# Graph kernel on Trainium2: the first add of the expert combine and a bias move to GpSimd, and the work between two attention layers starts with a group of two tiles

## The diff under test

Between the expert layer and the first attention layer, the scaled add of the first expert's result, one instruction on VectorE, becomes two on GpSimd: the result is scaled in its buffer, then added to X; VectorE waits for it tile by tile and adds the second result. Between the attention layers the work is cut in six groups (2, 3, 5, 5, 5, 5 tiles); the denominators of the first two tiles are inverted first, the others behind the division of the first group; GpSimd adds the bias and then clears the group's accumulators; VectorE divides three groups before the first ELU, and ScalarE takes its exponentials two groups ahead. In the last stage only a wait count and the arguments of a helper change.

```diff
--- before.py
+++ after.py
@@ -1342,17 +1342,26 @@
             dve_down(MT - 1)
 
 
+        HALF0 = 2
+
+        def pool_combine():
+            for g in range(NGR):
+                y = YB[g % 2]
+                for i0, i1 in ((0, 2), (2, GT)) if g == 0 else ((0, GT),):
+                    pool.wait_ge(*((d_c2, 32) if i1 == 2 else (d_cb[g % 2], 32 * (g // 2 + 1))))
+                    for n in range(i0, i1):
+                        i = g * GT + n
+                        v = pl.put(pool.tensor_scalar(y[:, 0, n], y[:, 0, n], m8[:, i, 0:1], None, ALU.mult))
+                        pool.wait_ge(pl.sem, v)
+                        pool.tensor_tensor(X[:, i, :], X[:, i, :], y[:, 0, n], ALU.add).then_inc(ru_ok, 1)
+
         def dve_combine(g):
             y = YB[g % 2]
             for i0, i1 in ((0, 2), (2, GT)) if g == 0 else ((0, GT),):
                 vec.wait_ge(*((d_c2, 32) if i1 == 2 else (d_cb[g % 2], 32 * (g // 2 + 1))))
-                half = []
                 for n in range(i0, i1):
                     i = g * GT + n
-                    half.append(dv.put(vec.scalar_tensor_tensor(X[:, i, :], y[:, 0, n], m8[:, i, 0:1], X[:, i, :], ALU.mult, ALU.add)))
-                for n in range(i0, i1):
-                    i = g * GT + n
-                    vec.wait_ge(dv.sem, half[n - i0])
+                    vec.wait_ge(ru_ok, HALF0 + i + 1)
                     vec.scalar_tensor_tensor(X[:, i, :], y[:, 1, n], m8[:, i, 1:2], X[:, i, :], ALU.mult, ALU.add).then_inc(cb_ok, 1)
             vec.wait_ge(cb_ok, g * GT + GT)
 
@@ -1793,18 +1802,27 @@
                 weave(chain(turns_of(weigh(n) if n_on else none(), late), open_sums(n) if n_on else none()),
                       values(q) if q_on else none())
 
-        def dve_denominators():
-            step(vec.tensor_scalar(ft[:, 0:NS * 8], acc3[:, :, 32], 1e-16, None, ALU.add))
-            step(vec.reciprocal(ft[:, 0:NS * 8], ft[:, 0:NS * 8]))
-
-        def dve_heads(g, done):
-            t0 = g * GT
-            vec.tensor_tensor(O[g % 3].rearrange("p t (h c) -> p (t h) c", c=32), acc3[:, t0 * 8:(t0 + GT) * 8, 0:32],
-                              ft[:, t0 * 8:(t0 + GT) * 8].rearrange("p (n o) -> p n o", o=1).to_broadcast([P, 8 * GT, 32]),
+        def dve_denominators(t0, t1):
+            n = slice(t0 * 8, t1 * 8)
+            step(vec.tensor_scalar(ft[:, n], acc3[:, n, 32], 1e-16, None, ALU.add))
+            step(vec.reciprocal(ft[:, n], ft[:, n]))
+
+        def dve_heads(t0, t1, done):
+            o = O[t0 // GT % 3][:, t0 % GT:t0 % GT + t1 - t0]
+            vec.tensor_tensor(o.rearrange("p t (h c) -> p (t h) c", c=32), acc3[:, t0 * 8:t1 * 8, 0:32],
+                              ft[:, t0 * 8:t1 * 8].rearrange("p (n o) -> p n o", o=1).to_broadcast([P, 8 * (t1 - t0), 32]),
                               ALU.mult).then_inc(done, 1)
 
+        GROUPS = ((0, 2), (2, 5), (5, 10), (10, 15), (15, 20), (20, 25))
+        NGP = len(GROUPS)
+
+        def of_group(buf, n):
+            t0, t1 = GROUPS[n]
+            return buf[t0 // GT % 3][:, t0 % GT:t0 % GT + t1 - t0]
+
 
         def pool_first_layer():
+            pool_combine()
             pl.put(pool.memset(ACC[:, LOW:], 0.0))
 
         def dve_first_layer():
@@ -1814,33 +1832,42 @@
 
 
         def dve_second_layer():
-            dve_denominators()
+            def heads(n):
+                if n > 3:
+                    vec.wait_ge(tp_ok, ELU + (n - 3) * GT)
+                dve_heads(*GROUPS[n], nm_ok)
+
+            def elu(n):
+                x, e = of_group(O, n), of_group(O2, n)
+                vec.wait_ge(el_ok, n + 1)
+                step(vec.tensor_scalar(e, e, 1.0, -1.0, ALU.min, ALU.add))
+                vec.scalar_tensor_tensor(x, x, 0.0, e, ALU.max, ALU.add).then_inc(xn_ok, GROUPS[n][1] - GROUPS[n][0])
+
+            dve_denominators(*GROUPS[0])
+            heads(0)
+            dve_denominators(GROUPS[0][1], NT)
+            heads(1)
             vec.memset(hst, 1.0).then_inc(one_ok, 1)
-            for g in range(NGR + 1):
-                if g < NGR:
-                    b = g % 3
-                    if g > 2:
-                        vec.wait_ge(tp_ok, ELU + (g - 2) * GT)
-                    dve_heads(g, nm_ok)
-                    vec.wait_ge(nm_ok, g + 1)
-                    vec.tensor_tensor(O[b], O[b], bb2[0].rearrange("p (o c) -> p o c", o=1).to_broadcast([P, GT, D]),
-                                      ALU.add).then_inc(el_in, 1)
-                if g:
-                    b = (g - 1) % 3
-                    vec.wait_ge(el_ok, g)
-                    step(vec.tensor_scalar(O2[b], O2[b], 1.0, -1.0, ALU.min, ALU.add))
-                    vec.scalar_tensor_tensor(O[b], O[b], 0.0, O2[b], ALU.max, ALU.add).then_inc(xn_ok, 5)
+            heads(2)
+            elu(0)
+            elu(1)
+            for n in range(2, NGP):
+                if n + 1 < NGP:
+                    heads(n + 1)
+                elu(n)
 
         def act_second_layer():
             go = act_project(1)
-            def exps(g):
-                act.wait_ge(el_in, g + 1)
-                act.activation(O2[g % 3], O[g % 3], ACT.Exp).then_inc(el_ok, 1)
+
+            def exps(n):
+                act.wait_ge(el_in, n + 1)
+                act.activation(of_group(O2, n), of_group(O, n), ACT.Exp).then_inc(el_ok, 1)
 
             exps(0)
+            exps(1)
             for i in range(NT):
-                if i % GT == 0 and i // GT + 1 < NGR:
-                    exps(i // GT + 1)
+                if i % GT == 0 and i // GT + 2 < NGP:
+                    exps(i // GT + 2)
                 act_turned(ELU, i)
                 if i > 1:
                     go(i - 2)
@@ -1850,7 +1877,8 @@
         def pe_second_layer():
             go = pe_project(1)
             for i in range(NT):
-                pe_turn(ELU, i, O[i // GT % 3][:, i % GT, :], ELU + i + 1 if i % GT == 0 else 0)
+                first = any(i == t0 for t0, _ in GROUPS)
+                pe_turn(ELU, i, O[i // GT % 3][:, i % GT, :], ELU + i + 1 if first else 0)
                 if i > 1:
                     ten.wait_ge(xt_ok, ELU + i - 1)
                     go(i - 2)
@@ -1859,12 +1887,13 @@
                 go(i)
 
         def pool_second_layer():
-            for g in range(NGR):
-                t0 = g * GT
-                pool.wait_ge(nm_ok, g + 1)
-                if g == 0:
-                    pool.memset(ACC[:, NT * MSG:], 0.0)
-                pool.memset(ACC[:, t0 * MSG:(t0 + GT) * MSG], 0.0)
+            for n, (t0, t1) in enumerate(GROUPS):
+                pool.wait_ge(nm_ok, n + 1)
+                x = of_group(O, n)
+                pool.tensor_tensor(x, x, bb2[0].rearrange("p (o c) -> p o c", o=1).to_broadcast([P, t1 - t0, D]),
+                                   ALU.add).then_inc(el_in, 1)
+                pool.memset(ACC[:, t0 * MSG:t1 * MSG], 0.0)
+            pool.memset(ACC[:, NT * MSG:], 0.0)
 
 
 
@@ -1930,9 +1959,9 @@
         def heads_and_rest(g):
 
             t0 = g * GT
-            dve_heads(g, nm_ok)
+            dve_heads(t0, t0 + GT, nm_ok)
             yield
-            vec.wait_ge(nm_ok, NGR + g + 1)
+            vec.wait_ge(nm_ok, NGP + g + 1)
             vec.wait_ge(dv.sem, dv.put(vec.tensor_tensor(X[:, t0:t0 + GT, :], X[:, t0:t0 + GT, :], O[g % 3], ALU.add)))
             yield
```

## What the kernel has to compute

```
# expert layer: each node takes the results of its two best experts, weighted
top_probs, top_idx = jax.lax.top_k(probs, 2)
top_probs = top_probs / jnp.sum(top_probs, axis=-1, keepdims=True)
...
x = x + jnp.einsum('bseo,bse->bso', expert_out, dispatch)
# attention, twice
h = (x @ W).reshape(N, HEADS, HEAD_DIM)
...
alpha = ex / (denom[dst] + 1e-16)
out = jax.ops.segment_sum(h[src] * alpha[:, :, None], dst, num_segments=N)
return out.reshape(N, HEADS * HEAD_DIM) + b
...
h = gat_conv(_layernorm(x), src, dst, W1, a_src1, a_dst1, b1)
h = jax.nn.elu(h)
out = gat_conv(h, src, dst, W2, a_src2, a_dst2, b2)
```

## Where the time went without the edit

| | |
|---|---|
| time, median of 3 runs | 2678.61 us (2677.53 to 2683.34) |
| the profiled execution | 2675.01 us, span 2673.2 us |
| busy: PE, DVE, ACT, POOL | 1930.9, 1545.3, 920.5, 1397.7 us |
| mean granted clock of TensorE | 0.841 |

### Profiler output for the unedited kernel

The page is one execution under the profiler, slowest core; times in us unless marked ns, Lnnn a source line. Parts: engine busy times, 40 slices in busy tenths (PEclk is TensorE's granted clock), DMA queues, the critical chain, the costliest instruction groups (busy, mean ns, idle before and its releaser), DMA issues.

```text
span 2673.2 us, 37572 instructions
## 1 busy us (share of the span) xinstructions
PE 1930.9 (72%) x10213; PEld 1474.5 (55%) x10213; DVE 1545.3 (58%) x4921; ACT 920.5 (34%) x2031; POOL 1397.7 (52%) x1413
## 2 busy tenths in 40 slices
PE   7999766666665699996366766665456666675799
PEld 5888644444443599996244444444344444444477
DVE  5200134334436755556368787788468787888744
ACT  4444499995002244443221111111311111112522
POOL 1100277777770233442477777771477777772233
PEclk9999877777777799998778788888778788888899
DMA  6544577775333699996455555551455555551000
GB/s 211 202 192 189 201 239 244 237 239 191 104 104 106 236 351 351 353 351 220 145 158 174 160 173 167 164 172 35 140 159 173 158 172 159 175 173 35 1 25 25
DMA packets 206433, 472.17 MB, mean 177 GB/s; under 512 B 33180, under 2 KB 99958, under 8 KB 199762
## 3 DMA queue, kind: packets, MB, share of 16 engines
q0 software_dynamic: 63424, 179.09, 23.4%
q1 hardware_dynamic: 111986, 188.65, 19.7%
q10 hardware_dynamic: 30816, 101.99, 10.5%
HBM read 365.49 MB, written 104.92 MB: 176 GB/s over the span
## 4 chain that ended last, share of the span: by engine, by line
PE 36%; POOL 32%; issue 14%; DVE 11%; DMA 5%; ACT 1%; DVEq 1%; POOLq 1%; SPq 0%; ACTq 0%
POOL arena L1474 18%; POOL arena L784 14%; PE banks L422 10%; PE banks L1267 9%; PE banks L1279 3%; DMA arena<-ht,srcT 3%; PE banks L1583 2%; PE banks L1584 2%; PE banks L1433 1%; DVE arena L1756 1%; PE banks L2175 1%; DVE arena L1672 1%; PE banks L2177 1%; PE banks L2176 1%; DVE bns L227 1%
## 5 line engine op out<-in xcount | busy, mean ns | idle before, releaser
L1474 POOL DMA_INDIRECT arena<-ht,srcT x784 | 785.3, 1002 | 312.3 <-issue 231.3
L784 POOL DMA_INDIRECT arena<-tr,idx1T x392 | 375.4, 958 | 327.0 <-DMA tr<-arena 207.9
L812 PE MATMUL banks<-arena 128*128 x884 | 321.0, 519 | 185.1 <-SPq L791 170.0
L1583 PE MATMUL banks<-arena,XT 128*128 128x264 f32 x884 | 370.6, 508 | 109.3 <-DVE arena L1756 85.3
L812 PEld LDWEIGHTS banks<-arena 128*128 128x128 f32 x884 | 213.4, 259 | 292.7 <-issue 258.5
L1584 PE MATMUL banks<-arena,XT 128*128 128x264 f32 x884 | 333.0, 465 | 0.0
L1756 DVE TENSOR_TENSOR arena<-arena,nrmT 128x528 f32<-128x528 f32 x442 | 309.4, 702 | 20.3 <-ACT nrmT L1530 18.3
L1583 PEld LDWEIGHTS banks<-arena,XT 128*128 128x128 f32 x884 | 182.4, 235 | 212.6 <-DVE arena L1756 142.3
L422 PE MATMUL banks<-parts 128*128 128x512 f32 x1200 | 274.9, 391 | 4.7 <-DVE parts L382 4.7
L835 DVE TENSOR_TENSOR X<-X,banks 128x256 f32 x221 | 91.8, 415 | 312.5 <-PE banks L812 311.6
L422 PEld LDWEIGHTS banks<-parts 128*128 128x128 f32 x1200 | 225.9, 189 | 52.3 <-issue 5.3
(11 more groups left out here) (370 smaller groups left out, 3027.8 us busy)
## 6 DMA issues: line engine op xcount, KB each, us to landing
arena<-in_L_ffn_w_dram SPq DMA_DIRECT2D x192, 512.0 KB, 6.1
tr<-arena SPq DMA_DIRECT2D x50, 1024.0 KB, 3.9
XT<-otd ACTq DMA_DIRECT2D x52, 512.0 KB, 4.4
arena<-ohd ACTq DMA_DIRECT2D x52, 512.0 KB, 5.8
arena<-dld ACTq DMA_DIRECT2D x28, 512.0 KB, 4.9
otd<-arena ACTq DMA_DIRECT2D x28, 512.0 KB, 4.8
ohd<-arena ACTq DMA_DIRECT2D x28, 512.0 KB, 3.1
arena<-ht,srcT POOLq DMA_INDIRECT x784
```

What stands on the lines that cost most here:

```text
L784: pool.indirect_dma_start(Gr[:, o:o + D], None, TR, bass.IndirectOffsetOnAxis(ap=idx1T[:, q:q + 1], axis=0)).then_inc(d_g[b % NG], 16)
L812: mm = ten.matmul(B[n][:, 0:D], OHr[:, n, h, :], Gr[:, h * D:][:, bass.ds(o, D)], start=(h == 0), stop=(h == 1))
L1474: pool.indirect_dma_start(Gall[:, o:o + ROW], None, HT[L], bass.IndirectOffsetOnAxis(ap=srcT[:, q:q + 1], axis=0)).then_inc(d_g[b % NG], 16)
L1583: ten.matmul(B[n][:, 0:MSG], OH[b][:, 2 * j, :], WG[:, j, 0, :], start=True, stop=False)
```

## Forecast, written ahead of the run

Two stretches on the path setting the end: VectorE pacing before the first attention layer (1 us gained), and TensorE's start between the attention layers (2 us). Sum: 3 us off 2678.6, about 2675.5 us, range 2669.5 to 2681.

## On the chip

About level: a run takes 0.47% more time than it did.

The changed kernel takes 2691.87 us (median of 8 runs, 2689.9 to 2694.73) against 2679.02 us before in the same sessions: ratio 1.0047, interval 1.0036 to 1.0058, 13 us slower. Its profiled execution took 2687.91 us (span 2686.2 us). The forecast was 2675.5 us with a range up to 2681, so both the number and the direction were wrong.

What follows compares the result with a forecast made beforehand.

Steps and rivals of the forecast that it cites:

- a gain of 1 us in the first of these stretches: Expert layer to first attention layer: fourth batch of normalized tiles at 1280.5 to 1282 instead of 1282.5, given 1 us.
- VectorE paces the first stretch at 7.9 us for five tiles, and without the first adds would take 5.9: Expert layer to first attention layer: moving the first scaled adds (1.98 us) off VectorE cuts 7.9 us a group to 5.9.
- POOL takes an estimated 1.17 us a tile: First stretch: POOL's dependent pair, add about 0.64 us from subtraction rows, scaling 0.4 to 0.5, plus a wait.
- The way in which it was said to end on the other side: First stretch: POOL's pair takes 1.5 us, fourth batch near 1288, 5.5 us late, kernel about 2682 us; slower had 0.08.
- POOL starts at 1248.1 us: First stretch: POOL starts both groups at 1248.1, needs 11.7 us; first normalized tile about 3.7 us later than 1258.85.
- Buffers may bind at 6.4 us a group: First stretch: cadence 6.4 instead of 5.9 where buffers bind; a 5.9 us load starts only when a group is combined.
- The stretch between the attention layers gives 2 us, because TensorE starts earlier: Between attention layers: ScalarE's exponential ends at 1868.8, against 1870.5 for the first copy before; so 2 us, not 4.

## Afterwards

### Why the prediction was wrong

The main cause: GpSimd (POOL) needs 1.70 us for what VectorE did in one operation of 0.48 us, and every tile of the combine goes through it. This part alone made the kernel 10 us slower (2688.07 against 2677.82 us); with POOL's scaling left out and its add kept, the kernel was back at 2677.00 us. The second cause lies between the attention layers, where the part of the change alone cost 5 us (2683.18 us): an add on POOL and an operation of VectorE at the same time do not overlap but wait for each other. The forecast was a gain of 1 us in the first of these stretches and of 2 us in the second; the trace of the whole change has 10.2 us lost in the first and 6.2 in the second.

Point by point:

- *VectorE paces the first stretch at 7.9 us for five tiles, and without the first adds would take 5.9.* The reading was right. The chain moved to POOL instead, at 9.05 us for five tiles (batches of normalized tiles at 1264.08, 1273.13 and 1282.17 us).
- *POOL takes an estimated 1.17 us a tile.* This is the step that failed, and the term that was mis-sized. The add was put at 0.64 us and measured 0.72; the scaling was put at 0.4 to 0.5 us, with no row of an operation of its kind to lean on, and measured 0.91. With 1.70 us a tile the fourth batch of normalized tiles began at 1291.03 us, not at 1280.5 to 1282. The limit was in sight. Five tiles have to stay under 7.9 us, which is 1.58 us a tile, and that is not yet enough, because VectorE can normalize its first tiles only when POOL has done ten. Over the whole stretch break-even is an estimated 1.4 us a tile: from the last scatter of the expert layer to the fourth batch it took 43.8 us before the change, less 6.2 until POOL can start and 2.7 from its last add to the batch, for 25 tiles. The one price that decided on which side the pair would fall was the one without a row. The way in which it was said to end on the other side (a pair of 1.5 us from VectorE's traffic or a slow scaling, 2682 us) named the mechanism and was still too small; it had a chance of 0.08.
- *POOL starts at 1248.1 us.* That was read from a piece of the chain. The first two tiles were there at 1244.76 us before the change (VectorE's timeline), and POOL started at 1243.87. The first batch of normalized tiles so came at 1264.08 us; counted from 1248.1 with 1.70 us a tile it would have been some 4 us later. The late start in the forecast hid part of what the wrong price was worth and did not change the sign.
- *Buffers may bind at 6.4 us a group.* They did not at POOL's pace: with the scaling POOL waited 2.1 us before its adds and 5.2 us before its scalings in all, the latter for the first load. With the scaling left out POOL did wait for loads, 15.7 us in all.
- *The stretch between the attention layers gives 2 us, because TensorE starts earlier.* The sum took each operation at the time it has alone. POOL's add of the bias was sized well (2.9 us forecast for 1280 columns, 2.91 measured at 1888.17), but VectorE's ELU on 512 columns took 2.71 and 3.17 us in place of the 0.42 and 0.69 that they took with the bias on VectorE. TensorE started 12.3 us after the first denominators (1866.25 to 1878.53) in place of 11.4, and it then ran dry: three later operations of VectorE took 3.99, 4.15 and 4.02 us, and TensorE waited three times for VectorE, 3.1 us in all, the last two times until 1894.56 and 1900.81. It was also busy for 2.1 us more (32.6 in place of 30.5): its granted clock was 0.50, the lower level, for the first 7.5 us after the start, where it had been for 3.7 us before the change. The stretch took 51.1 us in place of 44.9. With the bias back on VectorE and all the rest of the regrouping kept, the kernel took 2679.36 us, the same as before within its interval, so neither the six groups nor ScalarE's new order costs or gives anything that can be seen. And with adds on POOL that nobody waits for put into the kernel before, it took 2688.30 us against 2677.29: the mutual waiting costs by itself, whatever the path of the bias.
- *Not in the prediction at all:* POOL's clearing of the accumulators (5.3 us) now runs behind its part of the combine and so beside VectorE's normalizing. Five normalized tiles that take 1.70 us took 3.95 us there (1291.03 us, the clearing runs from 1288.23 to 1293.55), 2.25 us on the chain. In that execution most of it came back: TensorE went on at the full granted clock (1.00 from 1291 to 1294 us), where before the change it had begun its last 12 tiles at 0.58 (1282.5 to 1285.8 us), and from the start of the fourth batch to the gather it took 19.3 us in place of 18.8. With the scaling left out it met another batch and made it 7.94 us; clearing first brought that to 2.84 us and the kernel from 2677.00 to 2673.78, with intervals that overlap a little.

How the 10.2 us of the first stretch divide was not measured by runs apart, but the trace gives it. POOL's 25 tiles took 44.4 us from the start of the first scaling (1243.87) to the end of the last add (1288.29); undisturbed they are 42.6 (five tiles in 8.53 us, from 1245.58 to 1254.11), so waiting for VectorE put 1.8 us on them. POOL's own pace so accounts for an estimated 7.8 us, its waiting for 1.8, and 0.6 are what is left of the clearing behind it.

The Trainium skill ("SBUF — State Buffer", section "SBUF: two separate sides") says that VectorE and GpSimd share one port pair that an operation holds whole: a GpSimd operation shuts out a VectorE operation in its two-port mode, and one with two SBUF inputs if the GpSimd operation reads SBUF as well. The traces here agree: the clearing, which only writes, leaves VectorE's add at 1.49 us (before the change, both at 1863 us) and holds up its normalizing, and POOL's adds hold up both kinds; that the normalizing ran in the two-port mode no row shows. One case stays open. POOL's add on 768 columns shows as begun at 1870.08 us and took 4.06, yet VectorE's filling of 1088 columns with a constant (from 1870.17) and its division (from 1871.06) kept their 0.96 and 1.43 us, and the add ended 1.65 us after the division. There the engine that shows the earlier start did not go first, and why is not shown.

The Trainium skill ("GPSIMD Engine Reference", section "Elementwise — side-by-side cycle accounting") gives about 2.6 cycles for each element of a two-input add on GpSimd, at the page's 1.2 GHz an estimate of 2.8 us for 1280 columns without what each instruction costs to begin; the trace has 2.91.

### What to carry to other kernels

Moving an operation from VectorE to GpSimd can be worth it only if GpSimd's time for the whole dependent sequence, per tile, is under the time VectorE needs for all of its work on that tile (1.58 us here), and by a margin for what VectorE must wait before its first tile (here an estimated 1.4 us was break-even). Where no row has the operation, take its price as the thing to measure first: here one scaling at 0.91 us was worth 10 of the 13 us. Then ask what VectorE does at the same moments: an add on GpSimd is not work in parallel but work in turn with VectorE's two-input and scalar operations, even when nobody waits for its result. A clearing on GpSimd did nothing to VectorE's two-input adds and held up its normalizing; put it where VectorE is idle.

### What the runs showed of the hardware

- GpSimd: multiplying 256 columns by a value per partition took 0.91 us, adding two tensors of 256 columns 0.72, of 512 columns 1.26, of 1280 columns 2.91 with VectorE not in the way. VectorE does the scaling and the add of 256 columns in one operation of 0.48 us.
- An operation that meets one of the other engine shows the other's remaining time as its own duration, not as a wait: 0.69 became 3.17, 1.48 became 4.18, and 1.70 for five tiles became 7.94 us. The groups by shape give it away by a mean above that of the same shape elsewhere, or by a smaller tile that takes longer than a larger one.
- It goes both ways: an add on GpSimd of 2.91 us took 4.11 to 4.21 beside VectorE.
- Not every pair meets. VectorE's statistics of five tiles kept their 1.73 us beside GpSimd's scalings and adds (from 1253.19 us in the changed kernel), and in the kernel before a clearing and a two-input add kept their 1.20 and 1.49 us side by side (timelines of VectorE and POOL):

```profile
1862.89 1.49 DVE L1826 TENSOR_TENSOR arena<-arena 128x1280 f32<-128x1280 f32 x1
1863.24 1.20 POOL L1867 MEMSET arena<- 128x1320 f32 x1
```
